# Attention and a selective scan on one core: other lags and orders, PSUM operands, and another split of the scan inputs

## What was changed

In attention the lags grow from 29, 30, 32 to 30, 32, 34 and the ring from 38 to 40 slots. ScalarE copies a tile ahead of the exponential of its step, and VectorE takes the maximum of the tile before, read from PSUM and not from the ring; the score matmul therefore also waits for the maximum of three tiles back. In the scan stage silu adds the bias and multiplies straight from the convolution's PSUM (the biased copy on ScalarE is gone), and the norm's factor stands in PSUM. VectorE makes the inputs of the groups 0, 1 and 2 whole, GpSimd those of group 3 and the product delta*u, and the orders of the preparing steps on ScalarE, TensorE and VectorE change.

```diff
-SUB_LAG, EX_LAG, AV_LAG = 29, 30, 32
-RING = 38
+SUB_LAG, EX_LAG, AV_LAG = 30, 32, 34
+RING = 40
 def scores(b, i):                                        # TensorE
     pe.wait_ge(cp_s, done(TILES, b, i - 3))
+    pe.wait_ge(mx_s, done(TILES, b, i - 3))
...
 for i in range(STEPS):                                   # ScalarE
+    if i < TILES:
+        keep(b, i)
     if 0 <= i - EX_LAG < TILES:
         exponential(b, i - EX_LAG)
-    if i < TILES:
-        keep(b, i)
...
 def largest(b, i):                                       # VectorE
-        dve.tensor_tensor(tmax[:, c % 2, :], tmax[:, c % 2, :], slot(i), ALU.max).then_inc(mx_s, 1)
+        dve.tensor_tensor(tmax[:, c % 2, :], tmax[:, c % 2, :], pp[:, i % 3, 0:CH], ALU.max)\
+           .then_inc(mx_s, 1)
...
-                        if i < TILES:
-                            largest(b, i)
-                        if m == 2 and 0 < c <= NC:
+                        if 0 < i <= TILES:
+                            largest(b, i - 1)
+                        if m == 3 and 0 < c <= NC:
                             maxima(b * NC + c - 1)
...
 def conv(v, c):                                          # ScalarE, scan stage
-    act.activation(xN[:, at], M, ACT.Identity, bias=col("conv_b")).then_inc(cv_u, 1)
     act.activation(sg[:], M, ACT.Exp, bias=neg_conv_b[:], scale=-1.0).then_inc(cv_e, 1)
...
-    act.activation(yrs[:], yrs[:], ACT.Exp, scale=-0.5).then_inc(l_rs, 1)
+    act.activation(M, yrs[:], ACT.Exp, scale=-0.5).then_inc(l_rs, 1)
...
 def body(T):                                             # ScalarE
     prep_ln(T, 2)
+    if T.was(2):
+        sigmoid(v0 + NC + T.c_was)
     decay(T, 0, 3)
     carry(T, 0)
-    prep_bc(T, 2)
-    if T.was(2):
-        sigmoid(v0 + NC + T.c_was)
...
     decay(T, 0, 4)
+    prep_delta(T, 2)
     add_y(T, -1)
-    prep_delta(T, 2)
+    prep_bc(T, 2)
     decay(T, 0, 5)
     carry(T, 1)
+    decay(T, 0, 6)
     prep_z(T, 3)
-    decay(T, 0, 6)
     prep_over(T, 3)
     prep_far(T, 3)
     decay(T, 0, 7)
...
 def body(T):                                             # TensorE
     spread_b(T, 0, 2)
+    prep_delta(T, 2)
     m_read(T)
     prep_bc(T, 2)
-    prep_delta(T, 2)
+    spread_b(T, 1, 0)
+    sum_states(T, 0, 0)
     pe.wait_ge(bc_f, done(1, T.t(2)))
     x_made(T)
     prep_z(T, 3)
-    spread_b(T, 1, 0)
-    sum_states(T, 0, 0)
...
+def prep_du(T, off):                                     # GpSimd
+    t = T.t(off)
+    pool.wait_ge(dt_d, done(1, t))
+    if off > 0:
+        pool.wait_ge(ld_lo[T.par(off - 1)], 128 * T.half(off - 1) + 128)
+        pool.wait_ge(ld_hi[T.par(off - 1)], 128 * T.half(off - 1) + 128)
+    pool.tensor_tensor(st[:, 1, :], st[:, 0, :], inputs(T, off), ALU.mult).then_inc(dt_u, 1)
 def body(T):
     product(T, 0)
     scan_input(T, 0)
     product(T, 1)
     scan_input(T, 1)
     product(T, 2)
-    scan_input(T, 2)
     product(T, 3)
+    prep_du(T, 2)
...
 def scan_input(T, off, k):                               # VectorE
-    g = NG if k < 2 else 2
+    g = NG
...
-def prep_du(T, off):
-    dve.tensor_tensor(st[:, 1, :], S, inputs(T, off), ALU.mult).then_inc(dt_u, 1)
...
-    dve.tensor_tensor(xN[:, at], xN[:, at], sg[:], ALU.mult).then_inc(x_s, 1)
+    dve.scalar_tensor_tensor(xN[:, at], M, col("conv_b"), sg[:], ALU.add, ALU.mult).then_inc(x_s, 1)
...
-    dve.tensor_tensor(yc[:, at], yc[:, at], yrs[:], ALU.mult).then_inc(l_yn, 1)
+    dve.tensor_tensor(yc[:, at], yc[:, at], M, ALU.mult).then_inc(l_yn, 1)
...
 def body(T):                                             # VectorE
     scan(T, 2)
+    if T.was(2):
+        silu(v_was + NC, T.c_was)
     scan_input(T, 0, 2)
     scan(T, 3)
     scan(T, 4)
-    prep_du(T, 2)
-    if T.was(2):
-        silu(v_was + NC, T.c_was)
     scan(T, 5)
```

More of the change, by code:

```diff
@@ L177, in build @@
             cp_s = rated("cp_s", TILES)
-            mx_s = rated("mx_s", (NM - 1) * NC)
+            mx_s = rated("mx_s", TILES)
             mt_mm = rated("mt_mm", 2)
@@ L211, in build @@
             dv_s = rated("dv_s", NK - 1)
-            dp_s = rated("dp_s", 3)
+            dp_s = rated("dp_s", 2)
             e_s = rated("e_s", PAIRS)
@@ L233, in build @@
             cv_mm = rated("cv_mm", 1)
-            cv_u = rated("cv_u", 1)
             cv_e = rated("cv_e", 1)
@@ L451, in maxima_turned @@
                     g = b * NC + c
-                    pe.wait_ge(mx_s, done((NM - 1) * NC, b, added(c, NM - 1)))
+                    pe.wait_ge(mx_s, done(TILES, b, c * NM + NM - 1))
                     pe.wait_ge(ln_s, done_two(g - 2))
@@ L514, in _ @@
                             weigh(b, i - AV_LAG)
-                        if m == 3 and 0 < c <= NC:
+                        if m == 4 and 0 < c <= NC:
                             maxima_spread(b, c - 1)
@@ L518, in _ @@
                             pe.wait_ge(a_load, 16 * b + 32)
-                            pe.wait_ge(cp_s, done(TILES, b, TILES - 1))
+                            pe.wait_ge(mx_s, done(TILES, b, TILES - 1))
                         if 0 <= i - TILES < 2 * NC:
@@ L640, in largest @@
                     c, m = divmod(i, NM)
-                    n = (NM - 1) * NC
+                    dve.wait_ge(cp_s, done(TILES, b, i))
                     if m == 0:
-                        return
-                    dve.wait_ge(cp_s, done(TILES, b, i))
-                    if m == 1:
                         dve.wait_ge(mt_mm, done_two(b * NC + c - 2))
-                        dve.tensor_tensor(tmax[:, c % 2, :], slot(i - 1), slot(i), ALU.max).then_inc(mx_s, 1)
+                        dve.tensor_copy(tmax[:, c % 2, :], pp[:, i % 3, 0:CH]).then_inc(mx_s, 1)
                     else:
-                        dve.wait_ge(mx_s, done(n, b, added(c, m - 1)))
-                        dve.tensor_tensor(tmax[:, c % 2, :], tmax[:, c % 2, :], slot(i), ALU.max).then_inc(mx_s, 1)
+                        dve.wait_ge(mx_s, done(TILES, b, i - 1))
+                        dve.tensor_tensor(tmax[:, c % 2, :], tmax[:, c % 2, :], pp[:, i % 3, 0:CH], ALU.max)\
+                           .then_inc(mx_s, 1)
                 def maxima(g):
@@ L709, in build @@
             yc = sb("yc", [P, L], scope=s)
-            wb = sb("wb", [P, 2, 2 * NG + NK + 2, CH], scope=s)
+            wb = sb("wb", [P, 2, 2 * NG + NK + 1, CH], scope=s)
             hb = sb("hb", [P, NK, NG * TW + 1], scope=s)
@@ L743, in build @@
             block = s.enter_context(nc.Block())
-            DL, DU, BL, CN = 0, NG, 2 * NG, 2 * NG + 2
+            DL, DU, BL, CN = 0, NG, 2 * NG, 2 * NG + 1
             class Turn:
@@ L835, in spread_delta @@
                         sp.wait_ge(dv_s, done(NK - 1, T.t(), NK - 2))
-                        sp.wait_ge(dp_s, done(3, T.t(), 2))
+                        sp.wait_ge(dp_s, done(2, T.t(), 1))
                         sp.wait_ge(e_s, done(PAIRS, T.t(), PAIRS - 1))
@@ L849, in spread_bc @@
                         sp.wait_ge(p_s, done(PAIRS, T.t(-1), PAIRS - 1))
-                        sp.wait_ge(dp_s, done(3, T.t(-1), 2))
+                        sp.wait_ge(dp_s, done(2, T.t(-1), 1))
                     for j in range(NJ):
-                        src = bc_dram[p:p + 1].rearrange("o (k j) l -> o j k l", j=NJ)[:, j, NK - 2:, :]
+                        src = bc_dram[p:p + 1].rearrange("o (k j) l -> o j k l", j=NJ)[:, j, NK - 1:, :]
                         sp.dma_start(wb[j * DG:(j + 1) * DG, p, BL:CN + NK, :],
-                                     src.to_broadcast([DG, NK + 2, CH])).then_inc(ld_bc[p], 16)
+                                     src.to_broadcast([DG, NK + 1, CH])).then_inc(ld_bc[p], 16)
                 def body(T):
@@ L951, in conv @@
                             m_free(T)
-                            pe.wait_ge(cv_e, done(1, v - 1))
+                            pe.wait_ge(x_s, done(1, v - 1))
                         dy, dx = j % 3, 0 if j < 3 else 2
@@ L966, in tail_var @@
                     m_free(T)
-                    pe.wait_ge(l_ln, done(1, v - 1))
+                    pe.wait_ge(l_yn, done(1, v - 1))
                     pe.wait_ge(l_sq, done(1, v))
@@ L986, in m_read @@
                     if T.i == 1:
-                        pe.wait_ge(l_ln, done(1, v + c - 1))
+                        pe.wait_ge(l_yn, done(1, v + c - 1))
                         pe.wait_ge(l_yc, done(1, v + (NC - 1)))
                     if T.i == 2:
-                        pe.wait_ge(cv_e, done(1, v + NC + c - 1))
-                        pe.wait_ge(l_ln, done(1, v + (NC - 1)))
+                        pe.wait_ge(x_s, done(1, v + NC + c - 1))
+                        pe.wait_ge(l_yn, done(1, v + (NC - 1)))
                     if T.i == 3:
                         pe.wait_ge(l_bo, done(1, v + c - 1))
-                        pe.wait_ge(cv_e, done(1, v + NC + (NC - 1)))
+                        pe.wait_ge(x_s, done(1, v + NC + (NC - 1)))
                 def x_made(T):
@@ L1038, in _ @@
                     conv(c, c, range(6))
```

(29 more changed lines are left out.)

## The computation

```python
# layer 0, for each of 8 images, N = 56*56 = 3136, DI = 128
scores = einsum('bdn,bdm->bnm', theta, phi) * DI ** -0.5
p = softmax(scores, axis=-1)
t = einsum('bdm,bnm->bdn', g, p)
out = batch_norm(conv1x1(t, out_w, out_b)) + x
# layer 1: layernorm, then for each branch of 64 channels (Di = 128, K = 4 directions, N = 16 states)
x = silu(depthwise_conv3x3(x @ in_W) + conv_b)
xs = [x, x transposed, and both reversed]
delta = softplus(dt_W @ dts + dt_b)
def step(h, (d, u, Bv, Cv)):
    h = h * exp(d[..., None] * A) + (d * u)[..., None] * Bv
    return h, einsum('bkdn,bkn->bkd', h, Cv)
y = sum of the four directions (+ xs * Ds), layernorm, @ out_W, + skip * x
# then layernorm of the whole and a projection
```

## Where the time went without the edit

| what | value |
|---|---|
| median of 3 runs | 24977.26 us (24961.43 to 24984.17) |
| profiled execution | 24974.58 us, span 24972.6 us |
| busy: PE, DVE, ACT, POOL | 85%, 88%, 68%, 84% of the span |
| attention, from the start to about 4550 us | DVE busy in 5 tenths, PE in 7 to 8 |
| scan stage, from about 4700 to 24500 us | DVE and POOL busy in 9 tenths or more |
| scan on DVE, L1329, 128x898 | 7168 of them, 2.01 us each |
| scan input on DVE, L1339, 128x1792 | 2.00 us each |
| scan input on POOL, L1294, 128x896 | 2688 of them, 2.09 us each |
| delta times u on DVE, L1346, 128x448 from PSUM | 0.60 us each |
| norm multiplication on DVE, L1358, 128x448 | 0.95 us each, in every fourth round |
| reciprocal on DVE, L669, 128x448 | 2.95 us, one in a chunk of attention |
| DVE idle before L1329 in the whole run | 422.4 us, of that 415.6 behind ACT's exponentials L1087 |

### One profiled run, no edit

How to read it: one execution, slowest core, us unless ns; L and a number is a source line. 1 busy time by engine, 2 the same in 40 slices (tenths; PEclk the granted TensorE clock), 3 DMA queues, 4 the chain that set the end, 5 groups by cost and what they waited for, 6 DMA issues and landing times. The chain is left out here.

```text
span 24972.6 us, 307792 instructions
## 1 busy us (share of the span) xinstructions
PE 21144.1 (85%) x65258; PEld 7273.4 (29%) x65258; DVE 21917.4 (88%) x14636; ACT 16895.6 (68%) x33153; POOL 21083.8 (84%) x11431
## 2 busy tenths in 40 slices
PE   7777777788888888888888888888888888888888
PEld 3333333222222222222222222222222222222223
DVE  5555555799999999999999999999999999999994
ACT  3433333577777777777777777777777777777776
POOL 3333333699999999999999999999999999999994
PEclk8988888888888888888888888888888888888888
DMA  0000000477777777777777777777777777777774
GB/s 26 22 16 18 18 18 18 101 154 153 155 153 153 153 153 155 154 154 153 154 153 154 154 154 154 154 153 153 154 154 153 155 154 154 153 153 154 154 154 132
DMA packets 2053029, 3205.43 MB, mean 128 GB/s; under 512 B 318984, under 2 KB 2044104, under 8 KB 2044240
## 3 DMA queue, kind: packets, MB, share of 16 engines
q1 hardware_dynamic: 2050896, 3182.72, 58.7%
HBM read 1402.39 MB, written 131.24 MB: 61 GB/s over the span
## 5 line engine op out<-in xcount | busy, mean ns | idle before, releaser
L1329 DVE TENSOR_TENSOR_SCAN hb<-ex,hb 128x898 f32<-128x898 f32 x7168 | 14183.3, 2012 | 422.4 <-ACT ex L1087 415.6
L1281 POOL TENSOR_TENSOR prod<-hb,wb 128x896 f32<-128x896 f32 x7168 | 13880.3, 1955 | 727.2 <-DVE hb L1329 341.0
L1087 ACT ACTIVATE ex<-wb,A 128x448 f32<-128x448 f32 x14340 | 8544.9, 629 | 3877.7 <-DVE hb L1329 3817.0
L1294 POOL TENSOR_TENSOR hb<-wb 128x896 f32<-128x896 f32 x2688 | 5608.5, 2086 | 0.0
L910 PE MATMUL y_ps<-prod,sum_n 128*32 128x448 f32 x28704 | 3678.4, 589 | 1589.5 <-POOL prod L1281 1575.8
L1339 DVE TENSOR_TENSOR hb<-wb,d_ps 128x1792 f32<-128x1792 f32 (+1 forms) x2689 | 4525.9, 1683 | 32.1 <-PE d_ps L895 30.5
L895 PE MATMUL d_ps<-bcs,sel_b 32*128 32x448 f32 x5378 | 3058.2, 651 | 684.1 <-DVE hb L1339 664.9
L611 POOL TENSOR_TENSOR acc<-acc,ring 128x448 f32<-128x448 f32 (+1 forms) x1288 | 1512.6, 1174 | 1806.4 <-ACT ring L553 1786.4
L650 DVE TENSOR_TENSOR tmax<-tmax,ring 128x448 f32<-128x448 f32 x1288 | 1329.9, 1033 | 1354.2 <-ACT ring L549 1324.8
L553 ACT ACTIVATE ring<-ring 128x448 f32<-128x448 f32 x1400 | 791.6, 575 | 1937.7 <-DVE ring L660 1937.7
L910 PEld LDWEIGHTS y_ps<-prod,sum_n 128*32 128x32 f32 x28704 | 590.6, 110 | 4466.8 <-POOL prod L1281 2893.8
(11 more groups left out here) (173 smaller groups left out, 23387.9 us busy)
## 6 DMA issues: line engine op xcount, KB each, us to landing
wb<-st SPq DMA_DIRECT2D x14368, 112.0 KB, 2.3
wb<-scratch_bc SPq DMA_DIRECT2D x3588, 336.0 KB, 5.8
scratch_bc<-bcs SPq DMA_DIRECT2D x898, 56.0 KB, 6.6
xc_pad<-scratch_xn SPq DMA_DIRECT2D x34, 841.0 KB, 10.3
xc_pad<-scratch_xn SPq DMA_DIRECT2D x34, 840.8 KB, 14.4
xg<-in_x SPq DMA_DIRECT2D x9, 3136.0 KB, 10.2
scratch_xn<-xnp SPq DMA_DIRECT2D x58, 464.0 KB, 3.3
xs<-scratch_xn SPq DMA_DIRECT2D x231, 116.0 KB, 2.6
```

Source lines behind the costliest of these rows:

```text
L1087: ins = act.activation(ex[:, s % 2, 512 * i + 63 * (1 - i):512 * i + 63 * (1 - i) + CH], wb[:, T.par(off), DL + g, :], ACT.Exp, scale=A[:, ...
L1281: pool.tensor_tensor(prod[:, s % 4, :, :], state(k)[:, g:g + 2, :], wb[:, T.par(), CN + k:CN + k + 1, :].to_broadcast([P, 2, CH]), ALU.mult)\
L1294: pool.tensor_tensor(state(k)[:, g:g + 2, :], wb[:, T.par(), DU + g:DU + g + 2, :], wb[:, T.par(), b:b + 1, :].to_broadcast([P, 2, CH]), A ...
L1329: dve.tensor_tensor_scan(o, a, o, 0.0, ALU.mult, ALU.add).then_inc(h_s, 1)
```

## On the chip

The kernel now needs 2.8% less time.

The changed kernel takes 24291.24 us (median of 4 runs, 24242.27 to 24306.58) against 24969.92 us before: a ratio of 0.9724, 95% interval 0.9707 to 0.9741. That is 679 us less, where about 1400 were forecast, and it lies above the range of 23200 to 24000 us.

The account below looks back on a forecast made before the run. The prediction took a ring of waits, then TensorE, to bound attention and VectorE the scan stage: 24977 us less 1100 in attention and 300 in the scan stage, about 23560 us, range 23200 to 24000.

Parts of the forecast that it names:

- a ring of waits: Attention: copy, maximum, subtraction and exponential wait on each other once per score tile, 2.93 us; the change opens this.
- TensorE's busy time of before is the floor: Attention: once the waits open, TensorE's 2472 of 3400 us bounds the 4550 us stage at 3310; 3450 taken, 1100 saved.
- the clock may not hold: Attention: TensorE's granted clock of 0.89 might fall, one reason for taking 3450 us.
- The 0.75 us from one dense pair to the next: Attention: dense TensorE pairs start 0.75 us apart, a little better than the busy time has it.
- The sum itself: Whole kernel: 24977 us less 1100 in attention less 300 in the scan stage, given as about 23560 us.
- VectorE's work in a round stays the same: Scan stage: VectorE gains 0.93 us of scan input and loses 0.60 and 0.33 us per round, net nothing.
- VectorE's idle time in the scan stage falls by half: Scan stage: three ops moved behind decay six are hidden by a whole scan input; of 629 us idle, 300 saved.
- scores would wait for the maxima and close the ring again: Attention, way to slower: scores wait for maxima three tiles back, saving nothing; whole ends at 25250 us; chance of slower 0.02.
- the delta work adds 0.3 us to each round: Scan stage, same way to slower: later delta work on GpSimd and TensorE adds 0.3 us per round; chance of slower 0.02.

## Review

### Why the prediction was wrong

The main cause of the measured gain is attention: with that part of the change alone the kernel took 23544.8 us, 1425 us less than before. The main cause of the missed range is the scan stage: all that follows attention took 21184 us instead of 20438, so 746 us were given back where a gain of 300 was forecast. Direction 2, where a loop of waits now runs through all three engines, lost 2.27 us in each of its 224 rounds, about 508 us; direction 3, where the z product comes late, lost 1.79, about 401; the directions 0 and 1 won about 179 together.

- **That attention was paced by a ring of waits and not by an engine: right.** The copy, the maximum, the subtraction and the exponential of one step each waited for the one before, 2.91 us per tile, with TensorE busy 73% of the time. Exchanging the copy and the exponential on ScalarE, with nothing else changed, saved 1069 us of the 1427 in one run. The tile now takes 1.50 us, two products 0.75 us apart.
- **That TensorE's busy time of before is the floor, so that 1100 us are won: the size was off, 1427 were measured.** That busy time was no floor: for the same 8592 instructions it fell from 3308 to 2892 us. It held stretches at the lower clock (the sum of these instructions' durations fell from 4647 to 4273 us), and they overlap more when they stand close. The forecast also feared that the clock may not hold. It rose: the granted clock was 0.89 with TensorE 73% busy and is 0.96 with TensorE 93% busy, and a score product's instruction takes 543 ns on the mean instead of 573. The 0.75 us from one dense pair to the next, which the forecast named too, was the better measure. The sum itself, 24977 less 1100 less 300, is 23577 and not 23560; that changes nothing.
- **That VectorE's work in a round stays the same: right.** The whole input takes 2.00 us and silu fell from 1.63 to 0.66 us, the norm from about 1.0 to 0.60. By the traces VectorE is busy 21.5 us of a round in the mean of the four directions before, and 21.6 after.
- **That VectorE's idle time in the scan stage falls by half, 300 us, since ScalarE's z block moves behind decay six, where a scan input hides it: this is the step that failed.** The idle time doubled, from 629 to 1280 us. The step held in the directions 0 and 1, where the scans' wait for ScalarE fell from 0.79 and 0.54 to 0.39 and 0.31 us a round, and the rounds from 22.09 and 22.30 to 21.51 and 22.08 us. In the directions 2 and 3 they rose from 22.34 and 22.02 to 24.61 and 23.81. The forecast looked at each engine's sum and at ScalarE's order, and never followed TensorE's queue, which has the convolution in it in direction 2. In direction 2 the change closes a loop: VectorE's scan input for the third of four groups of states (group 2) now comes whole and behind silu; TensorE's next spread of B (the product that brings B to all partitions for an input) waits for it; the z product, from which delta is made, was put behind that spread; ScalarE reads z behind decay six; the convolution waits for the bank that z is in; and VectorE's input of group 1 waits for the spread behind the convolution. VectorE waited 622 us for that product over the stage, before 22 us. In direction 3 the z product is as late, and with it ScalarE's z block and the round's last decay: the scans wait 1.51 us a round for ScalarE, before 0.50.
- **How it was shown.** With the spread of B for group 1 moved ahead of the convolution's second half, the same work in another order, direction 2 fell from 24.61 to 22.75 us a round and the kernel took 23861 us. With the z product ahead of the spread again it took 23854 us, direction 3 fell from 23.81 to 22.74 us and direction 2 to 23.79, and the scans' wait for ScalarE fell from 625 to 264 us. With the old division of the inputs it took 23917 us and direction 2 fell to 23.36. Each cuts the loop at another place; these gains weren't measured together, and they need not add up.
- **That scores would wait for the maxima and close the ring again, or that the delta work adds 0.3 us to each round: the first didn't happen.** The mean round did grow, by 0.8 us, but in two directions only, and the runs that won part of it back moved the spread of B, the z product or the division of the inputs. The place of the delta work on TensorE wasn't tried by itself.
- **What was suspected and fell.** In the changed kernel the PSUM bank of silu and norm stays taken until VectorE has read it, and TensorE waits 0.74 us a round of direction 2 for that. But with both put back the kernel took 24857 us, 566 more: the two multiplications from SBUF take 1.46 and 1.04 us, silu's stands in the loop, and TensorE did its part of the loop at a lower granted clock. Nor are the new orders of TensorE and ScalarE a loss as a whole: with all but that of the sigmoid put back, and silu, norm and the new division left, it took 24770 us. There the bank did cost, since TensorE waited 3.01 us a round of direction 2 for silu with the delta and z products behind it, and the scans waited 1405 us for ScalarE. The old orders with silu and norm from SBUF, beside the new division, weren't run.
- **What stays open.** Direction 3 keeps 22.74 us with the z product first, against 22.02 before, all of it in its first and last rounds (24.1 and 25.0 us, before 22.4 and 21.1). No run put the spread early and the z product first together, so it isn't known whether both win back the whole 746 us.

A late product holds all that stand behind it. In one round of direction 2 of the changed kernel, VectorE had made group 0's input by 10700.60, which is all that the spread of B for group 1 had to wait for; it started 7.9 us later, at 10708.48, right behind the convolution's second half. The Trainium skill, "TensorE: Matmul & The Clock Gate", under "Step-by-step: what each phase is for", has it so: products stay in program order, and only the loads of weights are pulled ahead. The trace agrees.

### What to carry to other kernels

Equal sums of work on each engine say nothing of a loop of waits that runs through several of them: write down, for each stage variant, the chain from one operation to its own next instance, through every in-order queue that it passes, and compare its length with the round. Ask of each product or copy that is moved later in a queue what stands behind it there, in the variant with the most work on that engine. A stage where all engines idle in part and each waits for the next may be such a loop, and exchanging two statements can then be worth more than a faster instruction: here 1069 us, where the longer lags and the faster maximum together brought 358.

### What the hardware showed that was not expected

- The granted clock of TensorE rose with denser work. In attention it was 0.89 at 73% busy and 0.96 at 93% busy. In a loop of waits the clock lengthens the loop further: in one round of the changed kernel's direction 2 TensorE had waited 0.86, 0.93 and 1.32 us between its products, and the first half of the convolution then took 3.96 us at a granted clock of 0.62, most of it at 1.2 GHz; the second half, right behind other products, took 2.42 us at 2.4 GHz. With silu and norm from SBUF, where one of these waits grew, TensorE's and ScalarE's part of the loop took 0.96 us longer for the same work, with the granted clock down from 0.67 to 0.57 between spread and z.
- With silu put back to SBUF, a VectorE multiplication of 128x448 with both operands in SBUF took 1.46 us on the mean while GpSimd was multiplying beside it; silu with one operand in PSUM, which does an addition more, took 0.66 us. The Trainium skill, "SBUF — State Buffer", "SBUF: two separate sides", says that a VectorE operation with two SBUF inputs and a GpSimd one take the shared port pair as an exclusive lock for a whole instruction; this trace agrees in kind: the same VectorE operation took 0.63 us in the stage's prologue, where GpSimd was idle.
- Silu and norm take 0.80 and 0.45 us less from PSUM, 224 times each, 280 us by their sum; having them there was worth 566 us (604 with the z product first). The rest of it came in part from TensorE's clock, as above. An operation inside a loop of waits can cost more than its own length.
